# Joining an expert layer's rows inside the graph layer's first projection, and moving a row selection into the routing stage

**Profile.** One profiled execution on the slowest core, in us unless ns is written; L12 is line 12 of the kernel. 1 busy time (PEld: TensorE's weight loads), 2 busy tenths in 40 slices (PEclk: granted clock), 3 DMA queues, 4 the chain that ended last, 5 costly groups with the idle time before them and its releaser, 6 DMA issues. The chain is left out here.

```text
span 1120.7 us, 13038 instructions
## 1 busy us (share of the span) xinstructions
PE 806.3 (72%) x3455; PEld 573.4 (51%) x3456; DVE 564.6 (50%) x1326; ACT 218.0 (19%) x470; POOL 473.8 (42%) x429
## 2 busy tenths in 40 slices
PE   3534467621787777877777399798999799289994
PEld 2423356511455555554666144344666577279971
DVE  7874444413688888885364232642333237622222
ACT  3342122100122222222432000011211233111110
POOL 1677777775878777875102730403000003500000
PEclk9665555555899889899555599999999899579997
DMA  9222233234644555541741594412600304556502
GB/s 232 80 103 100 103 108 108 106 109 134 162 136 130 138 135 142 140 125 32 282 161 32 150 365 155 146 40 108 230 0 1 151 1 164 160 207 253 178 11 91
DMA packets 75777, 146.01 MB, mean 130 GB/s; under 512 B 17765, under 2 KB 43223, under 8 KB 72541
## 3 DMA queue, kind: packets, MB, share of 16 engines
q1 hardware_dynamic: 47289, 81.93, 22.6%
q0 software_dynamic: 22656, 44.21, 12.8%
q10 hardware_dynamic: 5748, 18.96, 5.0%
HBM read 94.97 MB, written 50.04 MB: 129 GB/s over the span
## 5 line engine op out<-in xcount | busy, mean ns | idle before, releaser
L185 POOL DMA_INDIRECT work<-hv_dram,we x176 | 207.6, 1180 | 62.1 <-issue 53.3
L179 POOL DMA_INDIRECT rec_dram<-we,posI x168 | 171.3, 1020 | 77.8 <-issue 41.1
L502 PE MATMUL PS<-we 128*125 128x500 bf16 x528 | 136.1, 370 | 71.7 <-DVE we L424 46.3
L502 PEld LDWEIGHTS PS<-we 128*125 128x125 bf16 x528 | 77.8, 150 | 114.8 <-DVE we L424 48.0
L506 PE MATMUL PS<-we 128*125 128x257 f32 x352 | 117.4, 418 | 25.3 <-DVE we L437 25.1
L471 PE MATMUL PS<-work 128*128 128x128 f32 x336 | 76.3, 409 | 58.7 <-DVE work L319 46.9
L471 PEld LDWEIGHTS PS<-work 128*128 128x128 f32 x336 | 71.0, 313 | 69.3 <-DVE work L319 54.0
L424 DVE TENSOR_SCALAR we<-iota_h,we 128x1250 bf16<-128x1250 f16 x176 | 93.5, 593 | 0.0
L506 PEld LDWEIGHTS PS<-we 128*125 128x125 f32 x352 | 57.8, 206 | 48.2 <-issue 33.5
L988 PE MATMUL PS<-we,sw_xbT 128*96 128x512 f32 x128 | 59.9, 613 | 0.1
L325 DVE TENSOR_TENSOR work<-PS,b2r 128x512 f32<-128x512 f32 x42 | 28.7, 684 | 60.2 <-PE PS L471 59.9
(11 more groups left out here) (365 smaller groups left out, 1364.4 us busy)
## 6 DMA issues: line engine op xcount, KB each, us to landing
we<-rec_dram SPq DMA_DIRECT2D x176, 130.0 KB, 2.1
we<-expert_w_d SPq DMA_DIRECT2D x16, 1024.0 KB, 12.3
xb<-zt SPq DMA_DIRECT2D x1, 9216.0 KB, 26.7
A<-xb SPq DMA_DIRECT2D x36, 256.0 KB, 3.2
mix_w<-w_d ACTq DMA_DIRECT2D x4, 2048.0 KB, 7.9
w1a<-w_d SPq DMA_DIRECT2D x1, 4096.0 KB, 13.5
A<-w_d SPq DMA_DIRECT2D x1, 4096.0 KB, 15.1
xb<-zt SPq DMA_DIRECT2D x1, 3072.0 KB, 10.9
```

The lines of the kernel that those rows point to most:

```text
L179: pool.indirect_dma_start(out=rec_dram, out_offset=bass.IndirectOffsetOnAxis(ap=posI[:, k:k + 1], axis=0), in_=pl[:, g % 4, j, :], in_offs ...
L185: pool.indirect_dma_start(out=G[:, g % RG, j, :], out_offset=None, in_=hv_dram, in_offset=bass.IndirectOffsetOnAxis(ap=rec[:, g % RG, j, R ...
L502: pe.matmul(PS[0:TN, q3, 0:n3], oB[:, g % 4, j, 0:TN], oD[:, g % 2, j, 500 * q3:500 * q3 + n3], start=False, stop=True, skip_group_check=True)
```

**Starting point.**

| what | us |
|---|---|
| three runs: lowest, median, highest | 1118.64, 1124.82, 1129.76 |
| the profiled execution, its span | 1122.46, 1120.7 |
| TensorE busy, over the span | 806.3 |
| VectorE busy | 564.6 |
| ScalarE busy | 218.0 |
| GpSimd busy | 473.8 |
| transfer of `g1w`, issue to landing | 4.8 |
| median landing of one gather of `yb` | 5.4 |

**Reference program.**

```python
# second layer (switch): y of the chosen expert, or the row itself beyond the capacity
xf = layernorm(x)
probs = softmax(xf @ switch_w.T + switch_b)
routes, route_probs = argmax(probs), max(probs)
buf = zeros((16, 93, 512)).at[routes, pos].set(xf)
y = einsum('ecd,efd->ecf', buf, expert_w) + expert_b[:, None, :]
gathered = y[routes, minimum(pos, 92)]
x = x + where(pos < 93, gathered, xf) * route_probs
# third layer, first half: h = layernorm(x) @ W1, then sums over edges
h = layernorm(x) @ W1
msg = h[src] * (dis[src] * dis[dst])[:, None]     # dis = rsqrt(degree)
out = segment_sum(msg, dst) + b1
```

**Patch.** The 60 matmuls that select rows of `A` move from behind the experts to the end of the routing block, and VectorE takes their residual (`rx`) between the first three experts. The gathers of `yb` leave the expert block: `lift` now issues them, into three buffers (`GR`), and each tile is joined, measured, scaled, normalised, turned and projected in turn. ScalarE takes over the normalisation and the high part of the product. The products have four PSUM banks instead of two, and the selection `chosen` runs three tiles behind. Of the four weight loads, `g1w` waits for the last rows of `yb`, and the other three wait until all tiles are joined.

```diff
+GR = 3
...
+        P["yout"] = yout
...
+                pe.wait_ge(S["to_ok"], 2)
+                for q, n in enumerate((500, 500, 250)):
+                    for t in range(NT):
+                        ins = pe.matmul(PS[0:NS, 5 + q, 0:n], P["sel"][:, t, :].bitcast(F32), A[:, t, 500 * q:500 * q + n], start=(t == 0), stop=(t == NT - 1))
+                ins.then_inc(S["sel_mm"], 1)
...
+                def residual(q, n):
+                    step = Steps(dve, S["near_ok"])
+                    step.n = 2 * q
+                    dve.wait_ge(S["sel_mm"], 1)
+                    at = slice(500 * q, 500 * q + n)
+                    step(dve.tensor_copy(near[:, 0:n], PS[0:NS, 5 + q, 0:n]))
+                    step(dve.tensor_tensor(rx[:, at], PS[0:NS, 5 + q, 0:n], near[:, 0:n].bitcast(F32), ALU.subtract))
...
+                    if e < 3:
+                        residual(e, (500, 500, 250)[e])
...
-                def joined(t):
-                    dve.wait_ge(S["st_ok"], t + 1)
-                    dve.bn_aggr(P["mv"][:, t, :], P["stats"][:, t, :]).then_inc(S["mv_ok"], 1)
-                step = Steps(dve, S["g_ok"])
-                for t in range(NT):
-                    dve.wait_ge(gin[t], 16)
-                    step.mark(dve.scalar_tensor_tensor(out=X[:, t, :], in0=gg[:, t, :], scalar=t0_[:, t:t + 1], in1=X[:, t, :], op0=ALU.mult, op1=ALU.add))
-                    if t >= 1:
-                        dve.wait_ge(S["g_ok"], t)
-                        dve.bn_stats(P["stats"][:, t - 1, :], X[:, t - 1, :]).then_inc(S["st_ok"], 1)
-                    if t >= 2:
-                        joined(t - 2)
-                step.wait()
-                dve.bn_stats(P["stats"][:, NT - 1, :], X[:, NT - 1, :]).then_inc(S["st_ok"], 1)
-                joined(NT - 2)
-                joined(NT - 1)
-                dve.wait_ge(S["mv_ok"], NT)
...
-                for r in range(4):
-                    pool.wait_ge(yout[r], 16 * (NX // 4))
-                for t in range(NT):
-                    pool.indirect_dma_start(out=gg[:, t, :], out_offset=None, in_=yb, in_offset=bass.IndirectOffsetOnAxis(ap=fri[:, t:t + 1], axis=0)).then_inc(gin[t], 16)
...
-                for q, n in enumerate((500, 500, 250)):
-                    for t in range(NT):
-                        ins = pe.matmul(PS[0:NS, 5 + q, 0:n], P["sel"][:, t, :].bitcast(F32), A[:, t, 500 * q:500 * q + n], start=(t == 0), stop=(t == NT - 1))
-                ins.then_inc(S["sel_mm"], 1)
-                pe.wait_ge(S["sel_mm"], 1)
...
+def lift(nc, P, X, PS, w, dis, hs, hx, yb, loads, w_in):
+    with Stage(nc, P, "p1", "step x_ok var_ok std_ok nm_ok xn_ok turned xs_ok mm hi_ok lo_ok sel_mm hx_ok") as st:
         S = st.S
-        mv, sel = P["mv"], P["sel"]
-        var, rstd, rtmp = st.sb("var", [TN, NT]), st.sb("rstd", [TN, NT]), st.sb("rtmp", [TN, NT])
-        xn, xs = st.sb("xn", [TN, 3, D]), st.sb("xs", [128, 2, KC * TN])
-        near = st.sb("near", [NS, 500], F32R)
+        gin = [st.kept_sem(f"gin{r}") for r in range(NT)]
+        sel, fri, share, yout = P["sel"], P["fri"], P["share"], P["yout"]
+        mv, rs, rt, nm = st.sb("mv", [TN, NT, 2]), st.sb("rs", [TN, NT]), st.sb("rt", [TN, NT]), st.sb("nm", [TN, NT])
+        xn, xs, gg = st.sb("xn", [TN, 3, D]), st.sb("xs", [128, 2, KC * TN]), st.sb("gg", [TN, GR, D])
         with st.block() as block:
             @block.sync
             def _(sp):
-                for dst, src, signal in loads:
+                for r in range(4):
+                    sp.wait_ge(yout[r], 16 * (NX // 4))
+                dst, src, signal = loads[0]
+                sp.dma_start(dst, src).then_inc(signal, 16)
+                sp.wait_ge(S["x_ok"], NT)
+                for dst, src, signal in loads[1:]:
                     sp.dma_start(dst, src).then_inc(signal, 16)
+            @block.gpsimd
+            def _(pool):
+                for r in range(4):
+                    pool.wait_ge(yout[r], 16 * (NX // 4))
+                for t in range(NT):
+                    if t >= GR:
+                        pool.wait_ge(S["x_ok"], t - GR + 1)
+                    pool.indirect_dma_start(out=gg[:, t % GR, :], out_offset=None, in_=yb, in_offset=bass.IndirectOffsetOnAxis(ap=fri[:, t:t + 1], axis=0)).then_inc(gin[t], 16)
             @block.vector
             def _(dve):
-                step = Steps(dve, S["dve"])
-                step(dve.tensor_scalar(var[:, :], mv[:, :, 1], 1e-5, None, ALU.add))
-                dve.sem_inc(S["var_ok"], 1)
-                dve.wait_ge(S["std_ok"], 1)
-                step(dve.reciprocal(rstd[:, :], rstd[:, :]))
-                step(dve.tensor_tensor(rtmp[:, :], rstd[:, :], rstd[:, :], ALU.mult))
-                step(dve.tensor_tensor(rtmp[:, :], rtmp[:, :], var[:, :], ALU.mult))
-                step(dve.tensor_scalar(rtmp[:, :], rtmp[:, :], -0.5, 1.5, ALU.mult, ALU.add))
-                step(dve.tensor_tensor(rstd[:, :], rstd[:, :], rtmp[:, :], ALU.mult))
-                def normal(t):
+                step = Steps(dve, S["step"])
+                def moments(t):
+                    dve.wait_ge(gin[t], 16)
+                    dve.scalar_tensor_tensor(out=X[:, t, :], in0=gg[:, t % GR, :], scalar=share[:, t:t + 1], in1=X[:, t, :], op0=ALU.mult, op1=ALU.add).then_inc(S["x_ok"], 1)
+                    dve.wait_ge(S["x_ok"], t + 1)
+                    step(dve.bn_stats(P["stats"][:, t, :], X[:, t, :]))
+                    step(dve.bn_aggr(mv[:, t, :], P["stats"][:, t, :]))
+                    dve.tensor_scalar(rt[:, t:t + 1], mv[:, t, 1:2], 1e-5, None, ALU.add).then_inc(S["var_ok"], 1)
+                def scales(t):
+                    a, v = rs[:, t:t + 1], rt[:, t:t + 1]
+                    dve.wait_ge(S["std_ok"], t + 1)
+                    step(dve.reciprocal(a, a))
+                    step(dve.scalar_tensor_tensor(out=v, in0=v, scalar=a, in1=a, op0=ALU.mult, op1=ALU.mult))
+                    step(dve.tensor_scalar(v, v, -0.5, 1.5, ALU.mult, ALU.add))
+                    step(dve.tensor_tensor(a, a, v, ALU.mult))
+                    dve.scalar_tensor_tensor(out=nm[:, t:t + 1], in0=mv[:, t, 0:1], scalar=-1.0, in1=a, op0=ALU.mult, op1=ALU.mult).then_inc(S["nm_ok"], 1)
+                def low(t):
+                    dve.wait_ge(S["hi_ok"], t + 1)
+                    dve.scalar_tensor_tensor(out=hs[:, 1, t, :], in0=PS[0:TN, 2 + t % 4, :], scalar=dis[:, t:t + 1], in1=hs[:, 0, t, :].bitcast(F32), op0=ALU.mult, op1=ALU.subtract).then_inc(S["lo_ok"], 1)
+                for t in range(NT + 3):
+                    if t < NT:
+                        moments(t)
+                        scales(t)
                     if t >= 3:
-                        dve.wait_ge(S["turned"], t - 2)
-                    dve.tensor_scalar(xn[:, t % 3, :], X[:, t, :], mv[:, t, 0:1], rstd[:, t:t + 1], ALU.subtract, ALU.mult).then_inc(S["xn_ok"], 1)
-                def residual(q, n):
-                    at = slice(500 * q, 500 * q + n)
-                    dve.tensor_copy(near[:, 0:n], PS[0:NS, 5 + q, 0:n]).then_inc(S["near_ok"], 1)
-                    dve.wait_ge(S["near_ok"], 2 * q + 1)
-                    dve.tensor_tensor(rx[:, at], PS[0:NS, 5 + q, 0:n], near[:, 0:n].bitcast(F32), ALU.subtract).then_inc(S["near_ok"], 1)
-                    dve.wait_ge(S["near_ok"], 2 * q + 2)
-                normal(0)
-                normal(1)
-                for t in range(NT):
-                    if t + 2 < NT:
-                        normal(t + 2)
-                    if t < 3:
-                        residual(t, (500, 500, 250)[t])
-                    dve.wait_ge(S["mm"], t + 1)
-                    dve.tensor_scalar(hs[:, 0, t, :], PS[0:TN, 2 + t % 2, :], dis[:, t:t + 1], None, ALU.mult).then_inc(S["hi_ok"], 1)
-                    dve.wait_ge(S["hi_ok"], t + 1)
-                    dve.scalar_tensor_tensor(out=hs[:, 1, t, :], in0=PS[0:TN, 2 + t % 2, :], scalar=dis[:, t:t + 1], in1=hs[:, 0, t, :].bitcast(F32), op0=ALU.mult, op1=ALU.subtract).then_inc(S["lo_ok"], 1)
+                        low(t - 3)
             @block.scalar
             def _(act):
-                act.wait_ge(S["var_ok"], 1)
-                act.activation(rstd[:, :], var[:, :], ACT.Sqrt).then_inc(S["std_ok"], 1)
-                for t in range(NT):
+                def normal(t):
+                    act.wait_ge(S["nm_ok"], t + 1)
+                    if t >= 3:
+                        act.wait_ge(S["turned"], t - 2)
+                    act.activation(xn[:, t % 3, :], X[:, t, :], ACT.Identity, bias=nm[:, t:t + 1], scale=rs[:, t:t + 1]).then_inc(S["xn_ok"], 1)
+                def turned(t):
                     act.wait_ge(S["turned"], t + 1)
                     if t >= 2:
                         act.wait_ge(S["mm"], t - 1)
                     act.activation(xs[:, t % 2, :], PS[:, t % 2, 0:KC * TN], ACT.Copy).then_inc(S["xs_ok"], 1)
+                def high(t):
+                    act.wait_ge(S["mm"], t + 1)
```

(70 more changed lines are left out.)

**Predicted.** The prediction took the order of events, not a busy engine, to set the time around the change. Its terms, +7.5 - 11.5 - 0.8 + 1, gave about -4 us: 1121 us, between 1113 and 1130.

**After the run.** Change in run time: -0.64%.

The changed kernel took 1116.97 us (median of 20 runs, 1109.88 to 1122.15) against 1122.76 us before (20 runs, 1118.53 to 1129.76): the ratio is 0.9936, with a 95% interval of 0.9918 to 0.9955. (The ratio is not the quotient of the medians; that is 0.9948, 5.8 us less.) The change gains 0.5 to 0.6%. The profiled execution has a span of 1119.2 us against 1120.7, but it had come to the last placed row 3.7 us later than that of before (616.73 against 612.99 us), in a part that the change leaves as it was. So stretches between events say more here than the span.

A forecast was written before the change was run, and what follows sets the result against it.

The forecast's parts named there:

- The selection becomes 24.6 us and the experts start 8 us later, with 1 us returned: +7.5.: Routing's end: selection fills a 23.34 us gap, some 7 us at half clock, ending near 637.8; experts start later, +7.5 us.
- The first product ends near 722 instead of 733.6, so -11.5.: Projection's start: two joined tiles at about 3.5 us each on VectorE, first projection from 715.5 at half clock; -11.5 us.
- 1 us for gathers that share the queues with the first weight: Start of the projection's block: gathers sharing the queues with the `g1w` load cost about 1 us.
- The other nine tiles stay bound by TensorE at 4.3 us, as VectorE needs about 4.2; 0.8 us comes back.: Remaining projection tiles: TensorE sets 4.3 us a tile, VectorE needs about 4.2; the later `chosen` gives back 0.8 us.
- The feared case: Projection: per-tile VectorE steps with a ScalarE round trip take over 5.5 us, adding some 12 us; slower by over 1%: 0.09.

**Why the prediction was right in its way and wrong in its sizes.**

The prediction was a gain of about 4 us, 1121 us, with 1113 to 1130 as its range. The kernel took 1116.97 us against 1122.76, ratio 0.9936 (0.9918 to 0.9955): the forecast way, inside the range, somewhat larger. The 1121 us were counted from 1124.82, the median of the three runs known then; from 1122.76 the same 4 us give 1119.

**The main cause** is that the projection no longer waits for all ten gathered tiles. From the first matmul of the degrees (the sums of `A` right behind the last expert) to the second tile's product with `W1`, the second projection, passed 37.0 us before and pass 25.9 after: 11.1 us less. This works only because the 21 us of row selection were taken out of the gathers' way in the same change, and 3.9 of the 11.1 us only because the later weight loads are held back. Each half alone makes the kernel slower: with the selection left behind the experts and only the projection joined, the time was 1129.81 us (ratio 1.0071) and the same stretch 46.7 us; with the selection moved and the projection left as it was, 1128.51 us (ratio 1.0054) and 37.0 us, not a microsecond saved. Together they give 0.9936.

- *"The selection becomes 24.6 us and the experts start 8 us later, with 1 us returned: +7.5."* The mechanism held and the size was too large for the profiled run. (8 less 1 is 7, too, not 7.5.) The selection took 22.72 us, since the granted clock rose from 0.50 to 1.00 some 3 us after its first matmul and not 7; the experts' first turn came 6.1 us later behind the last placed row than before (26.27 against 20.17), and the degrees 4.8 us later (88.74 against 83.90), as the first turn took 0.89 us instead of 1.54 and the first expert 5.17 instead of 6.07. Three other kernels with the selection at this place (the projection of before, all weights loaded at once, two banks) paid 5.9, 7.4 and 7.3 us (89.79, 91.25 and 91.21). So the price varies between 4.8 and 7.4 us against one and the same profile of before, and 7.5 was its upper end. Most of that spread is the granted clock: 1.5 us in the selection (22.72 to 24.23) and up to 0.9 from the first turn to the degrees (62.5 to 63.4); with two banks the load also landed 0.7 us later. This is the mis-sized term.
- *"The first product ends near 722 instead of 733.6, so -11.5."* Counted from the degrees, 25.1 us were forecast and 25.6 measured, and errors of both signs made the two so close. The product was to start 18.6 us behind the degrees and started 20.2 behind them: the first gather was issued 5.3 us behind the degrees instead of 4.6, and its join came 6.9 us after the issue instead of 5.4, while a tile cost VectorE 3.07 us (717.62 to 720.69) and not 3.5. On the other side the product itself took 5.38 us, and 6.5 had been left for it. Most of the later join had a term of its own, 1 us for gathers that share the queues with the first weight.
- *The held-back weight loads* had no term. With all four loads issued together the same stretch grew from 25.9 to 29.8 us, and the kernel took 1121.07 us (0.9984, interval 0.9957 to 1.0011). The prediction's single microsecond for gathers beside the first weight's load was about right for that load (6.9 us from issue to join, 5.4 before), but it passed over what the other three would have cost. With all four together no gain is clear of the noise.
- *"The other nine tiles stay bound by TensorE at 4.3 us, as VectorE needs about 4.2; 0.8 us comes back."* From the second projection to the convolution pass 41.9 us instead of 42.9, so 1.0 came back. The delayed `chosen` matmuls (the selection from the product) gave it back, by the rows: before, the products followed each other every 4.32 us; now the third and the fourth come 3.86 us behind the one before, with none of those matmuls between, and only then every 4.32. The postponed ones run at the end, where TensorE had waited 1.16 us for VectorE's last low part and now waits 0.17. In those 3.86 us VectorE kept pace (joins at 733.50, 737.36, 741.22), so it had more slack than thought. The feared case, 5.5 us a tile on VectorE and 1133 us in all, was far off.
- *The four banks* were given no gain, rightly: with two banks the time was 1116.38 us (0.9961), and the two stretches behind the first matmul of the degrees were as long as with four, within 0.15 us.

The sum over the profiled runs is +4.8 - 11.1 - 1.0 = -7.3 us, against the forecast of -4. With the mean price of the four kernels that have the selection in the routing (90.2 - 83.9 = 6.3 us) it is -5.8, the difference of the medians. That these two agree to a tenth is luck: the three kernels without the selection there range from 82.27 to 84.05 us in the same stretch, each from a single profile.

The place of the selection is almost free to choose. With it at the head of the projection's block, under the gathers, the kernel took 1117.32 us (0.9972, interval 0.9940 to 1.0004), and the whole stretch was 2.1 us longer than with the change: the routing was 6.5 us shorter and the first product ran at the full clock, but it could start only when the selection had ended, 30.6 us behind the degrees instead of 20.2. The times don't separate the two places.

The Trainium skill, in "TensorE: Matmul & The Clock Gate", section "Part 1: The HAM clock gate (the "warmup" mystery)", says that the same kernel can show a different number of slow matmuls from run to run, depending on the monitor's phase when it starts. The runs here are in keeping with it: the same 60 matmuls, one profile each of four kernels, took 22.72, 23.64, 24.02 and 24.23 us in the same place of the program, and 21.18 us behind the experts, where the clock was full throughout. The Trainium skill's page "DMA: Bandwidth & Descriptors", section "Queues, rings and completion order", says that each DMA engine takes turns between the queues it has work for, packet by packet. The delay of the first gather, from 6.9 to 10.7 us between issue and join, beside more than twice the weight traffic (2.27 MB against 1.05 MB in 12 us) is in keeping with that; no run here shows the order of single packets.

**What to carry to other kernels.**

When two changes each look neutral or bad, ask whether one removes what keeps the other from paying. Here filler work beside the gathers was free as long as the gathers set the pace, and became the pace as soon as they no longer did. And before splitting a stage into tiles, look at what shares the queues with the first transfer: loads of which the largest is first used some 75 us later (785.49) were worth 3.9 us when held back, while two more PSUM banks were worth nothing. And an engine's wait is a cost only if something behind it comes later for it: VectorE's 3.81 us beside the moved selection cost nothing.

**What the runs showed of the hardware that was not expected.**

In these traces a gap of 2.8 to 3.3 us costs TensorE its full clock, even where work has begun again before the clock falls. Before the change the convolution starts 2.8 us behind the last selection; the granted clock is 0.71 for 775 to 778 us and 0.59 for 778 to 780, and 1.00 only after. The changed kernel's convolution also starts 2.8 us behind, at 773.22, with 0.66 for 775 to 778 and 1.00 after. The rows of before (columns of the stretches: length, TensorE busy, weight loads, VectorE, ScalarE, GpSimd, granted clock, DMA share, GB/s):

```profile
776.77 6.19 PE L1118 MATMUL PS<-hs,Ac 125*125 125x512 f32 x20 [2.80 <-ACT Ac L1201]
...
775.00:778.00 3.00, 1.23 (x3) 1.06 (x4) 0.00 (x0) 2.48 (x3) 2.62 (x1) 0.71 0.49 183
778.00:780.00 2.00, 2.00 (x6) 1.53 (x6) 0.00 (x0) 0.00 (x0) 2.00 (x1) 0.59 1.03 383
780.00:782.00 2.00, 2.00 (x10) 1.62 (x9) 0.00 (x0) 0.00 (x0) 2.00 (x1) 1.00 1.04 381
```

In the changed kernel the experts start 3.3 us behind the selection, at 643.00, and the clock goes the same way. The stretches of the changed kernel:

```profile
618.00:620.00 2.00, 2.00 (x4) 0.56 (x3) 2.00 (x4) 0.00 (x0) 1.49 (x2) 0.50 0.49 122
620.00:622.00 2.00, 2.00 (x6) 0.67 (x5) 2.00 (x5) 0.00 (x0) 1.65 (x1) 0.99 0.66 178
...
624.00:640.00 16.00, 15.68 (x48) 6.30 (x46) 0.66 (x2) 0.00 (x0) 4.09 (x4) 1.00 0.24 66
640.00:643.00 3.00, 0.01 (x1) 0.01 (x1) 0.00 (x0) 0.00 (x0) 2.92 (x2) 1.00 0.55 171
643.00:645.00 2.00, 1.60 (x9) 1.10 (x10) 1.42 (x3) 0.00 (x0) 2.00 (x1) 0.74 0.88 289
645.00:647.00 2.00, 2.00 (x4) 0.64 (x3) 0.86 (x2) 0.00 (x0) 1.92 (x2) 0.50 0.93 267
647.00:649.00 2.00, 2.00 (x6) 0.84 (x5) 0.00 (x0) 0.00 (x0) 1.92 (x2) 0.91 0.90 263
```

The first two lines are the start of the selection: 3 us at 0.50, then full clock. Behind it the clock is 1.00 while TensorE idles and 0.50 while it works. It doesn't always last through the gap: with two banks, in the same gap, it is 0.71 while TensorE does nothing.

```profile
640.00:642.00 2.00, 0.00 (x0) 0.00 (x0) 0.00 (x0) 0.00 (x0) 1.92 (x2) 0.71 0.91 253
```

So warming TensorE in the gap gave back only 1.3 us in the changed kernel: the first turn of the experts came 6.1 us later than before, the degrees 4.8 us later. In two of the other three kernels with the selection there it gave back 0.4 and 0.8 us (7.7 and 8.1 us later at the first turn, 7.4 and 7.3 at the degrees).
